# Attention scores as fp32 matmuls on four row tiles, token halves on partitions, and the value matmuls of two steps issued together

**Profile.** The page is one execution under the profiler, slowest core; times in us unless marked ns, Lnnn a source line. Parts: engine busy times, 40 slices in busy tenths (PEclk is TensorE's granted clock), DMA queues, the critical chain, the costliest instruction groups (busy, mean ns, idle before and its releaser), DMA issues.

```text
span 417.1 us, 5910 instructions
## 1 busy us (share of the span) xinstructions
PE 359.8 (86%) x2164; PEld 121.0 (29%) x2164; DVE 260.2 (62%) x557; ACT 212.4 (51%) x390; POOL 44.4 (11%) x38
## 2 busy tenths in 40 slices
PE   3776799999999996999999998999989999828960
PEld 2221133333333342223333332233323332313210
DVE  0035989999883784469983885569876831421222
ACT  1110156666664764455655665656567675524521
POOL 9020200200120200001130200001210000110001
PEclk9989579999999999699999998999989999965897
DMA  8545050510620307000400316002100300100041
GB/s 296 240 114 114 4 213 1 122 34 2 199 94 0 77 6 176 3 2 1 102 4 0 75 50 130 4 0 62 44 2 1 88 20 2 25 0 2 2 102 25
DMA packets 9615, 25.43 MB, mean 61 GB/s; under 512 B 2460, under 2 KB 2716, under 8 KB 9588
## 3 DMA queue, kind: packets, MB, share of 16 engines
q1 hardware_dynamic: 9360, 23.93, 21.4%
q10 hardware_dynamic: 228, 1.14, 0.8%
HBM read 20.70 MB, written 4.36 MB: 60 GB/s over the span
## 4 chain that ended last, share of the span: by engine, by line
PE 61%; DVE 17%; DMA 10%; ACT 4%; SPq 4%; issue 3%; POOL 1%; POOLq 0%; ACTq 0%; DVEq 0%
PE bank L540 12%; PE bank L525 11%; PE bank L516 10%; DVE mx L874 7%; PE bank L475 6%; PE bank L610 6%; DMA kst<-qk_dram 5%; PE bank L630 3%; PE bank L616 3%; SPq L298 3%; PE bank L607 2%; PE bank L612 1%; DMA wgb<-gate_dram 1%; DMA pk<-pack 1%; PE bank L484 1%
## 5 line engine op out<-in xcount | busy, mean ns | idle before, releaser
L874 DVE TENSOR_REDUCE mx<-bank 128x1 f32<-128x512 f32 x256 | 164.7, 684 | 43.4 <-PE bank L516 42.9
L733 ACT ACTIVATE pt<-bank 128x512 f32<-128x512 f32 x256 | 137.8, 595 | 79.1 <-PE bank L525 78.5
L516 PE MATMUL bank<-kst,qst 96*128 96x512 bf16 x256 | 92.9, 400 | 14.1 <-DMA kst<-qk_dram 9.1
L540 PE MATMUL bank<-pt,vv 128*32 128x256 f32 x1024 | 80.5, 398 | 1.3 <-DVE osb L897 1.2
L525 PE MATMUL bank<-qst,kst 99*128 99x512 bf16 x256 | 80.4, 394 | 0.7 <-ACT pt L733 0.4
L516 PEld LDWEIGHTS bank<-kst,qst 96*128 96x128 bf16 x256 | 24.5, 99 | 76.6 <-DVE mx L874 37.4
L540 PEld LDWEIGHTS bank<-pt,vv 128*32 128x32 f32 x1024 | 22.2, 109 | 51.2 <-issue 22.9
L610 PE MATMUL bank<-h1t,pk 128*128 128x512 f32 x64 | 35.4, 675 | 0.7 <-issue 0.7
L388 POOL TENSOR_TENSOR st<-st,halfpow 128x8 f32<-128x8 f32 x8 | 13.1, 1641 | 214.0 <-DVE st L926 214.0
L475 PE MATMUL bank<-xs,wtok 128*64 128x512 f32 x128 | 33.2, 664 | 0.9 <-DVE wtok L841 0.9
L525 PEld LDWEIGHTS bank<-qst,kst 99*128 99x128 bf16 x256 | 20.1, 99 | 44.0 <-ACT pt L733 16.8
(11 more groups left out here) (100 smaller groups left out, 259.8 us busy)
## 6 DMA issues: line engine op xcount, KB each, us to landing
xs<-x SPq DMA_DIRECT2D x16, 544.0 KB, 7.7
wgb<-gate_dram SPq DMA_DIRECT2D x16, 256.0 KB, 4.7
qk_dram<-parts SPq DMA_DIRECT2D x24, 128.0 KB, 2.4
qst<-qk_dram SPq DMA_DIRECT2D x8, 192.0 KB, 3.2
kst<-qk_dram SPq DMA_DIRECT2D x8, 192.0 KB, 3.6
qst<-qk_dram SPq DMA_DIRECT2D x8, 128.0 KB, 3.1
kst<-qk_dram SPq DMA_DIRECT2D x8, 128.0 KB, 3.5
out<-y SPq DMA_DIRECT2D x8, 128.0 KB, 2.4
```

The costliest lines, as they stand in the source:

```text
L516: pe.matmul(bank[:, :], qst[0:KS, h, 128 * m:128 * m + 128], kst[0:KS, h, c * HALF:(c + 1) * HALF], start=True, stop=True).then_inc(sm_ful ...
L540: mm = pe.matmul(ot_bank[32 * j:32 * j + 32, 0:256], vv[:, m, h, :], pt[:, m % NPT, 256 * j:256 * j + 256], start=(m == 0), stop=(m == NT ...
L733: act.activation(pt[:, s % NPT, c * HALF:(c + 1) * HALF], r_bank[t.bank("r", key, 3)][:, :], ACT.Exp, scale=SCALE).then_inc(r_free, 1)
L874: dve.tensor_reduce(mx2[:, h, m, c:c + 1], sm_bank[t.bank("sm", key, 3)][:, :], AX.X, ALU.max).then_inc(sm_free, 1)
```

**Starting point.**

- time, median of 3 runs: 422.54 us (417.69 to 424.11)
- time of the profiled execution: 419.36 us
- span of the profiled execution: 417.1 us
- TensorE (PE) busy: 359.8 us (86%)
- VectorE (DVE) busy: 260.2 us (62%)
- ScalarE (ACT) busy: 212.4 us (51%)
- GpSimd (POOL) busy: 44.4 us (11%)
- mean granted TensorE clock: 0.933
- chain of work that ended last, by engine: PE 61%, DVE 17%, DMA 10%, ACT 4%

**Reference program.**

```python
# x: (4, 64, 128, 64); per image 1024 tokens of 64 features
xf = rfft(patches, norm='ortho')              # 16 patches of 16 samples, step 8
h = concat([xf.real, xf.imag]) @ W.T          # 1024 x 64
q, k, v = heads(clip(h) @ Wq.T + bq), ...     # 4 heads of 16
attn = softmax(q @ k.T / 4)                   # 1024 x 1024 for each head
a = (attn @ v).astype(bf16) @ Wo.T + bo
h = layernorm(h + a)
gates = softmax(h @ gW + gb); top 2 of 4 experts, their gates through softmax again
f = shared_mlp(h) + sum(top2 gate * expert_mlp(h))   # 64-64-128-64 and 4 x 64-128-64-64
out = layernorm(h + f)
```

**Modification.** Queries and keys stay fp32 and stay on chip: each head has a lane of 32 partitions, 16 rows for its dimensions and one for the maximum, and a score matmul uses the row tile of its lane. A step is one block of 128 keys and one half of the queries for two heads. Its two score matmuls are issued alternately with the row maxima of the other two heads (of this image, then of the next), so that the four matmuls stand on four row tiles and in four banks. The rings keep three banks each. The value matmuls of steps s-3 and s-2 are issued together at every odd step s. Tokens lie as two halves of 64 features on 128 partitions, so that the two halves of the first expert layer, of the second shared layer and of the projections of q and k are pairs of row tiles; the first shared layer is one matmul with a block-diagonal weight. The maxima go to the query lane by DMA from SBUF to SBUF. The prologue computes the maxima of 16 tiles where it computed 40; the first turn takes 80 instead of 64, most of them three to a step.

```diff
-TERMS_Q = (0, 1, 2, 0, 1, 0)
-TERMS_K = (2, 1, 0, 1, 0, 0)
-KS = 16 * len(TERMS_Q)
-KM = KS + 3
+LANE = 32
+KS, KM = DH, DH + 1
...
+BESIDE = {"loop": _beside({1: ("a", "t", 0, 1)}, _A1 + _N0, (2,) * 32),
+          "first": _beside({}, [("a", 0, 1)] + _A1 + _N0, (3,) * 26 + (2,) + (0,) * 5),
+          "last": _beside({1: ("a", "t", 0, 1)}, _A1, (2,) * 16 + (0,) * 16),
+          "epilogue": {_s: [] for _s in range(STEPS)}}
...
-        qst = sb("qst", [KM, H, N], BF16)
-        kst = sb("kst", [KM, H, N], BF16)
+        qf = sb("qf", [128, 2, N])
+        kf = sb("kf", [128, 2, N])
...
-                    pe.matmul(bank[:, :], qst[0:KS, h, 128 * m:128 * m + 128], kst[0:KS, h, c * HALF:(c + 1) * HALF],
-                              start=True, stop=True).then_inc(sm_full, 1)
+                pe.matmul(bank[:, :], qf[LANE * h:LANE * h + KS, b % 2, 128 * i:128 * i + 128],
+                          kf[LANE * h:LANE * h + KS, b % 2, k * HALF:(k + 1) * HALF],
+                          start=True, stop=True, tile_position=(LANE * h, 0)).then_inc(sm_full, 1)
...
+                bank = r_slot(t, ("a", "st", s, hh))
+                pe.matmul(bank[:, :], kf[LANE * h:LANE * h + KM, t.a % 2, 128 * m:128 * m + 128],
+                          qf[LANE * h:LANE * h + KM, t.a % 2, c * HALF:(c + 1) * HALF],
+                          start=True, stop=True, tile_position=(LANE * h, 0)).then_inc(r_full, 1)
+
+            def quad(t, s):
+
+                beside = t.beside[s]
+                for n in range(2):
+                    if t.a is not None:
+                        scores(t, s, n)
+                    for key in beside[n:n + 1]:
+                        maximum(t, key)
+                for key in beside[2:]:
+                    maximum(t, key)
...
+                for hh in range(2):
+                    for i in range(2):
+                        j = 2 * hh + i
+                        mm = pe.matmul(ot_bank[32 * j:32 * j + 32, 0:256], vv[:, b % 2, m, 2 * pair + hh, :],
+                                       pt[:, s % NPT, hh, 256 * i:256 * i + 256], start=(m == 0), stop=(m == 7),
+                                       tile_position=(0, 32 * j))
                 mm.then_inc(pv_done, 1)
...
+                if kind == "e1":
+                    e = step[1]
+                    for s in range(2):
+                        pe.matmul(r_slot(t, ("p", "e1", e, s))[:, :], w("e1", 64 * s, 64 * s + 64)[:, 128 * e:128 * e + 128],
+                                  h1t[64 * s:64 * s + 64, :], start=True, stop=True,
+                                  tile_position=(64 * s, 0)).then_inc(r_full, 1)
...
             def turn(t):
-                for s in range(STAGES):
-                    if t.a is not None:
-                        scores(t, s)
...
+                for s in range(STEPS):
+                    quad(t, s)
+                    if t.a is not None and s > LAG and s % 2:
+                        weigh(t, t.a, s - LAG - 1)
+                        weigh(t, t.a, s - LAG)
+                    if t.p is not None and s == LAG - 1:
+                        weigh(t, t.p, STEPS - 2)
+                        weigh(t, t.p, STEPS - 1)
                     if t.p is not None:
                         of_p(t, s)
```

More of the change, by code:

```diff
@@ L53 @@
 TOKEN_COLS = PACK["ident"][1]
-NX = NPATCH + 1
+NX = 9
 XC = 16
 XG = C // XC
[L60 to L89, removed]
@@ L115 @@
[L115 to L119, removed]
+XROW = 2 * NX * V
+STEPS = 32
+LAG = 2
+NPT = 4
+T3_AT, AOT_AT, WO_AT, SQUARES1_AT, VAR1_AT, NORM1_AT, H1T_AT, LOGITS_AT = 3, 4, 5, 5, 6, 8, 9, 10
+TOKEN_STEPS = (6, 6, 6, 6, 7, 7, 7, 7)
+CLIP_AT, QK_AT, V_AT = 8, 9, 11
@@ new lines, with _tiles @@
+LESS_AT, SHARE_AT, RANK_AT, CHOOSE_AT, GATES_AT = 11, 13, 14, 15, 16
+WEIGH_AT = {21: 0, 22: 1}
+L3_AT, R2T_AT, SQUARES2_AT, VAR2_AT, NORM2_AT = 24, 25, 25, 26, 28
+HEADS_AT = {0: 12, 1: 19, 2: 27}
+FFN_AT = {10: [("s1",)], 11: [("s2",)], 12: [("e1", 0)], 13: [("e1", 1)], 14: [("e2", 0, 0)], 15: [("e1", 2)],
+          16: [("e2", 1, 0)], 17: [("e1", 3)], 18: [("e2", 0, 1)], 19: [("e2", 1, 1)]}
+def _tiles(who, pair, c):
+    return [(who, "x", 2 * pair + hh, i, k) for i in range(4 * c, 4 * c + 4) for k in range(2) for hh in range(2)]
@@ new lines, in _beside @@
+def _beside(turned, quarters, counts):
+    line = [(who, pair, c, tile) for who, pair, c in quarters for tile in _tiles(who, pair, c)]
+    assert sum(counts) == len(line)
+    beside = {s: [] for s in range(STEPS)}
+    for s in range(STEPS):
+        mine, line = line[:counts[s]], line[counts[s]:]
+        beside[s] += [tile for _, _, _, tile in mine]
+        for who, pair, c in {q[:3]: None for q in mine}:
+            if not any(q[:3] == (who, pair, c) for q in line) and s + 2 < STEPS:
+                beside[s + 2].append((who, "t", pair, c))
+    for s, key in turned.items():
+        beside[s].append(key)
+    return beside
@@ L122, with __init__ @@
 class Turn:
-    def __init__(self, p, a, n, kind):
+    def __init__(self, p, a, n, kind, before):
         self.p, self.a, self.n, self.kind = p, a, n, kind
[L132 to L168, removed]
@@ L169 @@
-NPT = 4
+        self.beside = BESIDE.get(kind)
+        self.start = {r: before.start[r] + len(before.seq[r]) for r in ("sm", "r", "m")} if before else dict(sm=0, r=0, m=0)
+        sm, r, m = [], [], []
+        if kind == "prologue":
+            r += [("n", "q", 0), ("n", "q", 1)]
+            sm += [("n", "k", 0), ("n", "k", 1), ("n", "v")] + PROLOGUE_MAX + [("n", "t", 0, 0)]
+            m += [("n", "tok"), ("next", "tok")]
+        for s in range(STEPS if kind != "prologue" else 0):
+            if a is not None:
+                r += [("a", "st", s, hh) for hh in range(2)]
+            sm += self.beside[s]
+            if p is not None:
+                for at, name in ((T3_AT, "t3"), (AOT_AT, "aot"), (WO_AT, "wo"), (H1T_AT, "h1t"), (LOGITS_AT, "gl"),
+                                 (GATES_AT, "gt"), (R2T_AT, "r2t")):
+                    m += [("p", name)] if s == at else []
+                for step in FFN_AT.get(s, ()):
+                    r += [("p", *step, k) for k in range(2)] if step[0] in ("s2", "e1") else [("p", *step)]
+                sm += [("p", "l3")] if s == L3_AT else []
+            if a is not None:
+                m += [("a", f"t{q}") for q in HEADS_AT if HEADS_AT[q] == s]
+            if n is not None:
+                r += [("n", "q", 0), ("n", "q", 1)] if s == QK_AT else []
+                sm += [("n", "k", 0), ("n", "k", 1)] if s == QK_AT else []
+                sm += [("n", "v")] if s == V_AT else []
+                m += [("n", "tok")] if s == TOKEN_STEPS[0] and kind != "first" else []
@@ new lines, in __init__, with uses, bank, batch @@
+        self.seq = {"sm": sm, "r": r, "m": m}
+    def uses(self, ring, key):
+        return self.start[ring] + self.seq[ring].index(key)
+    def bank(self, ring, key):
+        return self.uses(ring, key) % 3
+    def batch(self, who):
+        return {"p": self.p, "a": self.a, "n": self.n, "next": (self.n or 0) + 1}[who]
+PROLOGUE_TURN = Turn(None, None, 0, "prologue", None)
+TURNS = [PROLOGUE_TURN]
+for _p, _a, _n, _kind in ((None, 0, 1, "first"), *((_b, _b + 1, _b + 2, "loop") for _b in range(B - 2)),
+                          (B - 2, B - 1, None, "last"), (B - 1, None, None, "epilogue")):
+    TURNS.append(Turn(_p, _a, _n, _kind, TURNS[-1]))
@@ L356, in _ @@
             load_x(1)
-            parts_to_dram(0, first=True)
-            stacks(0, 0)
-            stacks(0, 2)
-            max_rows(0, 0)
-            run_turns(turn)
+            max_row(PROLOGUE_TURN, "n", 0, 0)
+            for t in TURNS:
+                turn(t)
             sp.wait_ge(y_out, 32 * B + 1)
@@ L422, in _ @@
-            third_parts(0, first=True)
-            run_turns(turn)
         @block.tensor
@@ L480, in project_qk @@
             def project_qk(t):
-                pe.wait_ge(hc_done, 2 * t.n + 2)
-                for c in range(2):
-                    bank = sm_slot(t, ("n", "qk", c))
-                    pe.matmul(bank[:, :], w("wqk"), hc[:, c * HALF:(c + 1) * HALF],
-                              start=True, stop=True).then_inc(sm_full, 1)
+                pe.wait_ge(hc_done, t.n + 1)
+                for name, slot, full, ring in (("q", r_slot, r_full, "r"), ("k", sm_slot, sm_full, "sm")):
+                    for s in range(2):
+                        bank = slot(t, ("n", name, s))
+                        pe.matmul(bank[:, :], w("w" + name, 64 * s, 64 * s + 64), hc[64 * s:64 * s + 64, :],
+                                  start=True, stop=True, tile_position=(64 * s, 0)).then_inc(full, 1)
@@ L545, in turn_heads, with maximum @@
-            def turn_heads(t, who, pair):
-                b = t.p if who == "p" else t.a
-                m_slot(t, (who, ("t01", "t23")[pair]))
-                pe.wait_ge(osb_done, H * b + 2 * pair + 2)
-                for n in range(4):
```

(211 more changed lines are left out.)

675 lines of the change are left out of this document (218 added, 457 removed).

**After the run.** Slower: a run takes 42.1% more time than it did.

The changed kernel takes 597.58 us (median of 4 runs, 595.05 to 604.94) beside 421.24 us for the kernel before (417.69 to 424.11): 1.421 times as long, 95% interval 1.405 to 1.436. The ratio is taken without the slowest run of each kernel (604.94 and 424.11 us). The changed kernel is slower, by 176 us.

A forecast was written before the change was run, and what follows sets the result against it. TensorE was taken to bound the loop turns (busy 86.2 of 92.5 us). Two loop turns -16, last turn -8, epilogue -7, prologue -15, first turn +10 sum to -36 us, giving 387 us, 80% range 362 to 416.

The forecast's parts named there:

- a quad costs an estimated 1.1 us: Score and maximum matmuls: four row tiles run side by side, as four column tiles do, so a group takes 1.1 us.
- They were to lose 8 us each: Two loop turns: each loses about 12 us, gives back 4 us for the three-bank rings, net 8 us.
- the gain on TensorE: Loop turn: value matmuls save 3 us, shared layers some 2 us; first expert layer becomes four pairs, 4 x 1.1 us.
- The scores themselves gain little: Score matmuls: four bf16 tiles take two times 0.60 us, four fp32 row tiles an estimated 1.1 us.
- I give back 4 us: Loop turn: three-bank rings can't hold two whole quads, so a bank must be emptied before the second half; 4 us.
- Value matmuls of two steps for 1.07 us instead of twice 0.64: Value matmuls issued for two steps together save 0.2 us x 16, 3 us a turn.
- The first turn was charged 10 us: First turn: 16 maxima more at 0.68 us each, so 10 us go back.
- The prologue was to start the first scores at 37 us: Prologue: without splitting, DRAM trip and 24 of 40 maxima, 37 us instead of 52.3, 15 us less.
- The epilogue was to lose 7 us: Epilogue: 7 us less, where the first layers lie bare at clock 0.80.
- The strongest way to the other side: Quads fall into two successive pairs in half of 128 steps, 0.85 us each; clock sags in gaps; about 440 us.
- The chance of 0.80 for faster: Whole kernel: faster by over 2% 0.80, within 2% 0.08, slower 0.12.

**Why the prediction was wrong.**

The prediction was 387 us and "faster"; measured were 597.6 us against 421.2. The step that failed is the price of a group of four score and maximum matmuls on four row tiles: "a quad costs an estimated 1.1 us". It silently took the clock of the kernel before (0.93) over to a kernel whose score matmuls address 16 or 17 rows of a lane instead of 96 or 99. At the full clock the price was right (1.07 us from the start of a quad to the next work), but the granted clock fell to 0.723 on average, half of the full 2.4 GHz in the first turn, where TensorE was busy 100% of 166 us.

The main cause of the measured outcome is this fall of the clock. When the score matmuls of the changed kernel address all 32 rows of their lanes, with zeros in the added rows and nothing else changed, the clock is 0.906 and the time 497.6 us: 100 of the 176 us are back. When the score matmuls of the kernel before address 16 rows instead of 96 and 99, its clock falls from 0.94 to 0.755 and its time rises from 414.2 to 501.8 us.

The rest is some 80 us that addressing 32 rows did not give back. By stretches, the kernel with 32 rows against the kernel before: prologue 9.5 us less, first turn 52.9 more, the two loop turns 15.5 more, last turn 18.3 more, epilogue 0.6 more; together 77.8. An estimated 28 us of this is still clock: its first turn ran at 0.83 and its last at 0.90, which costs 117.9 x 0.17 and 84.9 x 0.10 us (by the same sum the kernel before loses 5 us there). Some 50 us are left, and the runs show only parts of their cause.

The loop turns are where the forecast can be judged at the full clock. They were to lose 8 us each. With 32 rows the second one took 98.0 us at a clock of 1.00, beside 89.7 before, so the gain on TensorE would not have come even without the fall.

"The scores themselves gain little" was wrong in sign. Four bf16 tiles of before were priced at twice 0.60 us, but these lengths overlap. The first two start at 278.28 us, the second two at 278.73:

```profile
278.73 0.60 PE L516 MATMUL bank<-kst,qst 96*128 96x512 bf16 x2
```

The next work starts at 279.25, so the four tiles held TensorE for 0.97 us. A whole quad of 1.07 us costs 0.1 us more, an estimated 3 us over the 32 quads of a turn. The other steps, one by one:

- "I give back 4 us" a loop turn for rings of three banks: about the right size at the full clock. Two quads in a row fall into one whole quad and two pairs. With the banks read in 64 of their 512 columns, so that they come free sooner, the second loop turn of the kernel with 32 rows took 93.1 us instead of 98.0; with value matmuls in every step, which leave time between quads, 96.3. The Trainium skill, "TensorEngine Tiling (Array Packing)", section Performance Considerations, says that tiling speeds up TensorE but not the reading of PSUM, which may become the bottleneck; these two runs agree, with 5 and 2 us. Even at 93.1 us the turn is longer than before, and no run says where the other time goes.
- Value matmuls of two steps for 1.07 us instead of twice 0.64: so it is, at the full clock (1.94 us at half). But issuing them together is what puts two quads back to back, and breaks the second; issued apart, they made the second loop turn 1.7 us shorter, so the saving of 0.2 us a pair cost more than it brought there.
- The first turn was charged 10 us, for 16 more maxima on VectorE. There TensorE ends last, not VectorE (busy 68.4 of 166.4 us). In 26 of its steps a third maximum can't join the quad, an estimated 28 us at most (26 times the 1.07 us that a quad or a single fp32 matmul holds TensorE at the full clock); no run took these maxima away, so that share of the 53 us is argued, not shown. Another 20 us of the 53 are the clock at 0.83.
- The prologue was to start the first scores at 37 us; it did at 42.4, 10 us earlier than before. The epilogue was to lose 7 us; from the output projection on it lost one (50.0 against 51.0).
- The strongest way to the other side named one thing that happened, quads in two pairs, and a clock that "sags in the gaps". There were hardly any gaps (TensorE idle 1.3 of 116.8 us in the first loop turn, at 0.81). Its 440 us held nothing for a clock that halves under full load.

The chance of 0.80 for faster rested on row tiles that no row of before showed. They ran side by side as assumed; the engine that ran them was slower.

**What to carry to other kernels.**

Before matmuls are made thinner in rows, ask what TensorE's granted clock does, and read the clock of each stretch beside its busy share: a fully busy engine at 0.5 is twice as slow as it looks. Where lanes have rows to spare, address all of them: rows of zeros cost no time here and gave 100 us back, though not the whole fall of the clock in the first turn. And four matmuls side by side need four free banks at once, so count the banks of two groups in a row, and put other work between groups rather than bundling it.

**What the runs showed of the hardware.**

The mean granted clock went with the rows that the score matmuls addressed, and not with what these held. On four row tiles, 16 and 17 rows gave 0.723, 32 rows gave 0.906 with zeros and 0.906 with data; in bf16 without row tiles, 96 and 99 rows gave 0.94 and 16 rows 0.755. Idle time isn't needed for a low clock: in 36 us of the last of these, and in nearly all of the first turn of the kernel after, TensorE was busy all the time at about half. The rows don't settle it alone either: with 32 rows the clock stood at 0.50 from 50 to 70 us with TensorE busy throughout, and in the epilogue, where TensorE was busy in 26 to 29 of some 50 us, it was 0.70 to 0.75 with 17 rows, 32 rows and in the kernel before alike. No run separates the rows that one instruction addresses from those that all four tiles address together, and none tried a count between 17 and 32 or between 32 and 96.

Added fp32 matmuls on the whole array, 256 columns in each step, raised the mean clock from 0.723 to 0.825, but left it near half in most of the first turn. Four fp32 matmuls of 512 columns on four row tiles, in four banks, took the time of one (1.07 us).
